# A GNN and graph-attention kernel: the first product into each mixing bank is replaced by a VectorE write

### Which function is being tuned?

```python
def gnn(node_feats, adj_matrix, w_self, w_neigh):
    s = adj_f @ node_feats[:, 0]
    neigh_term = s[:, None] * jnp.sum(w_neigh, axis=1)[None, :]
    return relu(node_feats @ w_self.T + neigh_term)

def gat(H, A, W, a_l, a_r):                     # 4 heads of 64
    mask = A + jnp.eye(n) > 0
    Wh = (H @ W).reshape(n, N_HEADS, D_K)
    sl = einsum('nhd,hd->nh', Wh, a_l)
    sr = einsum('nhd,hd->nh', Wh, a_r)
    e = leaky_relu(sl[:, :, None] + sr.T[None, :, :], 0.2)
    alpha = softmax(where(mask[:, None, :], e, -inf), axis=2)
    return elu(einsum('nhm,mhd->nhd', alpha, Wh).reshape(n, OUT_DIM))

h = relu(layernorm(x));  x = x + gnn(h, adj, ...)
h = relu(layernorm(x));  x = x + gat(h, adj, ...)
```

### What does the change do?

VectorE weighs the own rows with an instruction of their own, whose output is the pair's PSUM bank; the direct rows are weighed by a second instruction, in place as before. TensorE does the identity product for the direct rows alone and adds it and the listed products onto what stands in the bank. The wait for a free bank moves from TensorE to VectorE. Before the first pair TensorE writes each of the four banks once with a product, and VectorE waits for that in the first four pairs. The loop over dense tiles, in the first hunk, gets one more wait.

```diff
@@ -890,6 +890,7 @@
                     last = nc.tensor.matmul(p_row[:, 0:ROW], gT[0][:, c * P:(c + 1) * P], wx[:, c, :],
                                             start=(c == 0), stop=(c == DC - 1))
                 last.then_inc(d_row, 1)
+                pe.wait_ge(d_row_copied, i + 1)
             each_dense_tile(pe, products)
 
         table_step = sem("table_step")
@@ -899,6 +900,7 @@
         exp_done, mix_step, weights_spread, edge_step, weighed, direct_weighed = (
             sem(n) for n in ("exp_done", "mix_step", "weights_spread", "edge_step", "weighed", "direct_weighed"))
         mixed, low_step, res_ready, added = (sem(n) for n in ("mixed", "low_step", "res_ready", "added"))
+        banks_marked = sem("banks_marked")
         pair_no, later_pair, run_pairs = steps(RING2, PAIRS)
 
         EDGES = 2 * CHUNKS - 1
@@ -1053,11 +1055,10 @@
 
                 t = pair_no(k, r)
                 pe.wait_ge(direct_weighed, t + 1)
-                if later_pair(k):
-                    pe.wait_ge(added, t - RING2 + 1)
                 both = p_mix[r][:].rearrange("p (a d) -> p a d", a=2)
-                for j in range(ROWS):
-                    nc.tensor.matmul(both, ident[:], G[r][:, :, j, 0:D], start=(j == 0), stop=False)
+                for j in range(1, ROWS):
+                    nc.tensor.matmul(both, ident[:], G[r][:, :, j, 0:D], start=False, stop=False,
+                                     skip_group_check=True)
 
             def mix_edges(k, r):
                 pe.wait_ge(weighed, pair_no(k, r) + 1)
@@ -1065,11 +1066,17 @@
                 for a in range(2):
                     for c in range(CHUNKS):
                         last = nc.tensor.matmul(both[:, a], edges_to_rows(r, a, c), weighed_rows(k, r)[:, a + c], start=False,
-                                                stop=(a == 1 and c == CHUNKS - 1))
+                                                stop=False, skip_group_check=True)
                 last.then_inc(mixed, 1)
             pe.wait_ge(searched, TILES)
             for _ in range(40):
                 nc.tensor.matmul(p_pack[:], pack_w[:, 0, :], pack_w[:, 0:4, :], start=True, stop=True)
+            pe.wait_ge(onehot_step, TILES * OH)
+            pe.wait_ge(map_copied, TILES)
+            pe.wait_ge(upd_step, TILES * UPD)
+            pe.wait_ge(row_copied, TILES)
+            for bank in p_mix:
+                nc.tensor.matmul(bank[:], pack_w[:, 0, :], pack_w[:, 0:4, :], start=True, stop=True).then_inc(banks_marked, 1)
             run_pairs(pe, (scatter, 0), (spread, 1), (mix_direct, 1), (mix_edges, 1))
 
         def scalar_attend_tiles(act):
@@ -1175,12 +1182,21 @@
                 nc.vector.tensor_tensor(direct_w[r], pr[r][:, :, 0:ROWS, :], heads(rden[r], ROWS), ALU.mult
                                         ).then_inc(mix_step, 1)
 
+            def own_into_bank(k, r):
+                t = pair_no(k, r)
+                if not later_pair(k):
+                    dve.wait_ge(banks_marked, r + 1)
+                else:
+                    dve.wait_ge(added, t - RING2 + 1)
+                dve.wait_ge(mix_step, (t + 1) * MIX)
+                w = direct_w[r][:, :, 0, :].rearrange("p a (h o) -> p a h o", o=1).broadcast_to([P, 2, HEADS, DK])
+                nc.vector.tensor_tensor(p_mix[r][:].rearrange("p (a h k) -> p a h k", a=2, h=HEADS),
+                                        G[r][:, :, 0, 0:D].rearrange("p a (h k) -> p a h k", h=HEADS), w, ALU.mult)
+
             def weigh_direct(k, r):
-                dve.wait_ge(mix_step, (pair_no(k, r) + 1) * MIX)
-                rows_by_head = G[r][:, :, :, 0:D].rearrange("p a j d -> p (a j) d").rearrange("p n (h k) -> p n h k", h=HEADS)
-                w = direct_w[r].rearrange("p a j h -> p (a j) h").rearrange("p n (h o) -> p n h o", o=1
-                                                                            ).broadcast_to([P, 2 * ROWS, HEADS, DK])
-                nc.vector.tensor_tensor(rows_by_head, rows_by_head, w, ALU.mult).then_inc(direct_weighed, 1)
+                direct = G[r][:, :, 1, 0:D].rearrange("p a (h k) -> p a h k", h=HEADS)
+                w = direct_w[r][:, :, 1, :].rearrange("p a (h o) -> p a h o", o=1).broadcast_to([P, 2, HEADS, DK])
+                nc.vector.tensor_tensor(direct, direct, w, ALU.mult).then_inc(direct_weighed, 1)
 
             def select(k, r):
                 t = pair_no(k, r)
@@ -1217,7 +1233,8 @@
                 dve.wait_ge(low_step, t * 2 + 2)
                 nc.vector.tensor_tensor(res[r], res[r], low, ALU.subtract).then_inc(res_ready, 1)
 
-            run_pairs(dve, (place, 0), (sum_exps, 1), (score_direct, 0), (invert, 1), (add_x, 3), (weights, 1), (weigh_direct, 1),
+            run_pairs(dve, (place, 0), (sum_exps, 1), (score_direct, 0), (invert, 1), (add_x, 3), (weights, 1), (own_into_bank, 1),
+                (weigh_direct, 1),
                 (take_low, 3), (score_extra, 0), (select, 1), (mask, 0), (collapse, 1), (leaky, 0),
                 (weigh_extra, 1), (highest, 0), (shift, 0))
```

### What does the profiler show before the change?

The page is one execution under the profiler, slowest core; times in us unless marked ns, Lnnn a source line. Parts: engine busy times, 40 slices in busy tenths (PEclk is TensorE's granted clock), DMA queues, the critical chain, the costliest instruction groups (busy, mean ns, idle before and its releaser), DMA issues.

```text
span 951.1 us, 14390 instructions
## 1 busy us (share of the span) xinstructions
PE 729.7 (77%) x3611; PEld 467.6 (49%) x3612; DVE 711.3 (75%) x2972; ACT 343.2 (36%) x1225; POOL 346.5 (36%) x417
## 2 busy tenths in 40 slices
PE   1266776777677877777777788778778899999996
PEld 1034544544455444444454445444545566666664
DVE  6666777767776777677777667676775499999997
ACT  1022343334433433334334333343345144444442
POOL 1023323322332233223323322233222777777770
PEclk9989999989998999999999888998998899999999
DMA  9999999999999999999999999999921466666561
GB/s 298 409 425 418 417 422 424 423 420 422 422 422 421 422 421 419 411 416 404 414 415 409 413 407 399 417 408 409 421 101 53 134 172 173 179 176 182 172 184 66
DMA packets 67700, 321.99 MB, mean 339 GB/s; under 512 B 12984, under 2 KB 46867, under 8 KB 51232
## 3 DMA queue, kind: packets, MB, share of 16 engines
q1 hardware_dynamic: 44160, 293.88, 75.9%
q0 software_dynamic: 13056, 17.43, 7.9%
q10 hardware_dynamic: 10400, 9.74, 3.1%
HBM read 306.09 MB, written 17.07 MB: 340 GB/s over the span
## 4 chain that ended last, share of the span: by engine, by line
DMA 63%; DVE 12%; PE 10%; issue 7%; POOL 3%; SPq 2%; ACT 1%; ACTq 0%; POOLq 0%; DVEq 0%
DMA big<-in_adj_dram 61%; PE p_pack L729 9%; POOL big L1004 3%; SPq L266 2%; DVE big L1201 2%; DVE big L1218 2%; DVE big L1211 2%; DMA x_rows<-in_x_dram 1%; DMA big<-row_table,lists 1%; DVE big L1165 1%; ACT big L1095 1%; DVE big L1161 1%; DVE big L1157 1%; DVE big L1153 0%; DVE p_cnt L1192 0%
## 5 line engine op out<-in xcount | busy, mean ns | idle before, releaser
L729 PE MATMUL p_pack<-big,pack_w 128*128 128x512 fp8e5 x1024 | 282.3, 423 | 156.3 <-DMA big<-in_adj_dram 140.1
L319 POOL DMA_INDIRECT h0g<-h_table,nbr x192 | 192.1, 1000 | 474.9 <-ACT nbr L562 398.7
L729 PEld LDWEIGHTS p_pack<-big,pack_w 128*128 128x128 fp8e5 x1024 | 97.9, 102 | 294.0 <-issue 205.6
L1004 POOL DMA_INDIRECT big<-row_table,lists x144 | 144.5, 1003 | 62.3 <-issue 44.2
L390 DVE MAX8 tops<-p_pack 128x8 f32<-128x256 f32 x128 | 48.9, 424 | 130.0 <-PE p_pack L729 130.0
L530 ACT ACTIVATE nbr<-keys 128x1 uint32<-128x1 f32 x64 | 13.0, 204 | 351.3 <-DVE keys L425 351.3
L688 PE MATMUL p_u<-wselfT,big 128*128 128x256 f32 x256 | 69.0, 394 | 0.0
L714 PE MATMUL p_row<-w_gat_and_heads,big 128*128 128x264 f32 x256 | 67.7, 387 | 0.6 <-ACT rows L606 0.6
L590 ACT ACTIVATE big<-x_rows,nm,rs 128x256 f32<-128x256 f32 x64 | 38.5, 602 | 64.2 <-DVE nm L502 64.2
L1067 PE MATMUL p_u<-big 128*128 128x256 f32 x192 | 48.7, 397 | 6.3 <-DVE big L1201 6.2
L661 PEld LDWEIGHTS p_u<-beyond,mapT 128*128 128x128 f32 x256 | 45.6, 223 | 15.8 <-issue 6.1
(11 more groups left out here) (164 smaller groups left out, 1394.0 us busy)
## 6 DMA issues: line engine op xcount, KB each, us to landing
big<-in_adj_dram SPq DMA_DIRECT2D x128, 2048.0 KB, 18.4
row_table<-rows ACTq DMA_DIRECT2D x64, 132.0 KB, 9.6
big<-row_table SPq DMA_DIRECT2D x32, 264.0 KB, 3.1
x_rows<-in_x_dram SPq DMA_DIRECT2D x8, 1024.0 KB, 12.7
out_dram<-big SPq DMA_DIRECT2D x32, 256.0 KB, 2.9
h0g<-h_table,nbr POOLq DMA_INDIRECT x192, 6.3
big<-row_table,lists POOLq DMA_INDIRECT x144, 3.1
big<-in_L_gnn_w_self_dram ACTq DMA_DIRECT2D x1, 256.0 KB, 4.9
```

The costliest lines, as they stand in the source:

```text
L319: nc.gpsimd.indirect_dma_start(out=h0g[r][:, j:j + 1], out_offset=None, in_=h0_dram[:, :], in_offset=bass.IndirectOffsetOnAxis(ap=nbr[r][: ...
L729: last = nc.tensor.matmul(p_pack[:], pack_w[:, block_no, :], low_bytes(n % HALVES)[:, i, :], start=(block_no == 0), stop=(block_no == BLOC ...
L1004: nc.gpsimd.indirect_dma_start(out=dst, out_offset=None, in_=row_dram[:, :], in_offset=bass.IndirectOffsetOnAxis(ap=lists[r][:, n:n + 1], ...
```

### What were the times without the change?

| | |
|---|---|
| median of three executions | 951.9 us (950.4 to 952.82) |
| profiled execution, first to last instruction | 951.1 us, mean granted TensorE clock 0.945 |
| TensorE (PE) busy | 729.7 us, 77% |
| VectorE (DVE) busy | 711.3 us, 75% |
| ScalarE (ACT), GpSimd (POOL) busy | 343.2 us, 346.5 us |
| 0 to 714 us: DMA share, granted clock | 0.98, 0.94 |
| 761 to 926 us: PE, DVE, POOL busy, of 165 us | 156.25, 157.69, 123.19 us |
| 761 to 926 us: DMA share, granted clock | 0.65, 1.00 |

### Did it help?

Change in run time: +0.85%.

The kernel with the change takes 959.38 us (median of four, 958.41 to 962.34) against 952.05 us before. The ratio is 1.0085, 95% interval 1.0071 to 1.0100: slower by about 7.3 us, and above the forecast's range. Each ratio with its interval is an estimate of its own from the executions, and not the quotient of the two medians (here 1.0077). A profile shows one execution of a kernel.

The account below looks back on a forecast made before the run. The prediction took VectorE to set the pace in the stage of pairs; TensorE's saving counted near 0 and VectorE's addition 22 x 0.1 = 2.2 us on 952.05 us before, giving 954.0 us, range 951.0 to 959.0 us.

Parts of the forecast that it names:

- TensorE's saving is off the path, worth near 0: Stage of pairs: about 0.98 us a pair leaves TensorE, but in the shadow of VectorE's list work; path's worth near 0.
- a fall of the clock as a worse case: Stage of pairs: the granted clock, 1.00 there before, might fall as TensorE idles more; no size or chance of its own.
- 0.1 us more on VectorE a pair: VectorE's weighing, one 1024-wide instruction made two 512-wide: 0.06 us start to start, 0.14 by busy time; 0.1 with bank wait.
- GpSimd hides it in part, 22 pairs count: GpSimd's gathers set the pace at the start and near 890 us, hiding some addition; about 22 of 32 pairs, 2.2 us.
- Marking the banks is hidden: Before the first pair: marking the banks falls into TensorE's idle time ahead of the first scatter.
- The idle 0.26 us of VectorE might hang on TensorE: Steady pairs: TensorE's saving closes that idle time, 6 us over 25 pairs, hence 946 us; chance 0.11 of over 0.3% faster.

### Why the forecast of 954 us, in the range 951 to 959, was too low

**The main cause.** The change made the kernel slower by 7.3 us for two reasons of like size. A period is here the time from one pair to the next in the stage of pairs (from start to start of VectorE's weighing of the listed rows), and the listed products are the eight products by which TensorE sums these rows. First, TensorE, relieved of 0.98 us of products a pair, lost its full clock: in the profiled execution the granted clock fell to half (1.2 GHz) five times in the stage of pairs, where before it stood at full speed (2.4 GHz) from 757 us to the end of the stage. Second, VectorE, which sets the pace, got 0.14 us a pair more to do (one more instruction, one more wait). With VectorE's new program kept and TensorE's old amount of work restored by doing one product twice, the kernel took 955.5 us: 3.9 us of the loss gone. With VectorE's wait for a free bank moved to an earlier instruction besides, it took 957.0 us: 2.4 us gone. With the kernel before and one identity product simply left out, it took 956.5 us against 952.2, 4.4 us lost with VectorE untouched. The two parts, +0.39% for VectorE's program and +0.58% for TensorE's relief, add up to a little more than the whole, +0.85% (1.0071 to 1.0100); their intervals, 1.0027 to 1.0052 and 1.0041 to 1.0076, allow it. In the profiled execution the falls make about 4.9 us and VectorE's longer program 3.0 us net; by the medians of the kernels which of the two is the larger is not settled.

**"TensorE's saving is off the path, worth near 0": half right.** The identity product that was taken away did lie in the shadow of VectorE's work; the wait of the listed products for VectorE's weighed rows grew from 0.25 to 1.24 us and no period became shorter. These rows of the waits (who waited for whom, us in total, times, longest), over 761 to 950 us of the kernel after, add up to 36.3 us; before it was 8.4 us.

```profile
PE p_u L1068 <- DVE big L1217: 27.9, 23, 1.4
PE p_row L1068 <- DVE big L1217: 8.4, 7, 1.2
```

But relieving TensorE is not free. This is the step that failed: the forecast said "the saving only lengthens that wait" and took the price of the wait as zero. It named a fall of the clock as a worse case, gave it no time, and kept it out of the sum. Of the 5.4 us between forecast and measurement the falls are 4.9 us in the profiled execution. The profile after prices it: a listed group of 1.99 us takes 3.62 us at half clock, and 1.12 us of that reaches the end (a period of 7.29 instead of 6.17 us), since TensorE had 1.24 us of slack and the products of the next pair that stand behind it come late. Four such periods are 4.5 us; the fifth fall comes among the last pairs and makes the last period 6.30 us for 5.78, some 0.4 us beyond what VectorE added.

That the missing work brought the clock down is shown by the runs on either side. Busy 94 to 95% (before), 93% (before, with VectorE's instruction split) or 92 to 93% (the product doubled) of the steady stretch, TensorE kept the full clock through it; busy 79 to 81%, it lost it again and again, with VectorE's program changed or not. Each is one profiled execution. The idle time ahead of the listed products in an ordinary pair was 1.24 us. Work and idle time changed together in these runs, so whether the idle time or the smaller amount of work decides is not shown, nor why some pairs are hit and the others not. Waits of this length are not needed for a fall: in the profiled execution with the product doubled the clock fell once near the start, with TensorE's waits just before it 0.36 and 0.30 us, behind a gather for which VectorE had waited 0.98 us. The Trainium skill, "TensorE: Matmul & The Clock Gate", section "A second HAM failure mode: psum-queue depth-cycling", describes a kernel whose TensorE idles briefly but often between groups of matmuls and swings between half and full clock. The trace of the changed kernel agrees: full and half clock alternate, and the longest of the waits in the rows above is 1.4 us.

**"0.1 us more on VectorE a pair": mis-sized.** The forecast had 0.06 us from start to start, 0.14 us from busy times, and took 0.1. Measured: 6.17 against 6.03 us, 0.14 us. Splitting one instruction of 1024 elements into two of 512 makes 0.06 us of it; the kernel before with only that split has a period of 6.09 us and takes 954.0 us, 1.8 us more. The rest comes with one more semaphore wait, ahead of an instruction that has one already; the trace then shows an instruction of its own for it in VectorE's queue. With the wait put ahead of an earlier instruction, its 0.07 us went along (0.28 us became 0.21 at the one place, 0.12 became 0.19 at the other), and the period was 6.18 us. The destination in PSUM costs nothing that can be seen. The Trainium skill, "VectorE: DVE Perf Modes", section "The TRN2 errata — SBUF-src ops pay a fixed extra latency per instruction", says that a large instruction pays a latency once and small ones pay it each time, and has a fixed 58 cycles at 0.96 GHz for SBUF operands; that makes 0.06 us, an estimate from the page's figure. The step from 1.14 to 1.20 us in the traces agrees with it, and so do the start-to-start distances, 1.14 us for 1024 and 0.60 us for 512 elements, although one operand of these instructions, the weights, lies in PSUM.

**"GpSimd hides it in part, 22 pairs count": not borne out.** All 31 periods were lengthened: 31 x 0.14 = 4.3 us. Against that the profiled execution had a shorter first period (7.40 us for 7.88) and lost less to late gathers (one period of 6.39 us, for 6.39 and 6.54 us before), together some 1.3 us, which leaves 3.0 us. That lies at the places the forecast named and is of the size it gave (ten pairs at 0.1 us), but it is not shown to be GpSimd hiding the addition, for these places vary from kernel to kernel whatever was added. With the product doubled and the bank wait moved, the first period (7.90 us) and the late ones (6.54 and 6.59 us) were as long as before, nothing was hidden, and the stage took 4.4 us more; with only a product left out the first period was 6.80 us. The two kernels with VectorE's new program and TensorE's doubled product stand 3.3 and 4.8 us above the kernel before; in the first of them some 1.2 us is two long periods at the start, where the clock was lower too. So VectorE's net part lies between about 2 and 4.8 us, and the forecast's 2.2 us at the low edge of that.

**"Marking the banks is hidden": right.** The four products are over at 742.7 us, and the first scatter starts at 743.48 us, when VectorE has placed the rows, after TensorE has waited 0.77 us for them.

**"The idle 0.26 us of VectorE might hang on TensorE": not so.** With TensorE relieved alone the ordinary period stayed at 6.03 us.

### What carries over to other kernels?

Before work is taken off an engine that is not the bottleneck, ask what its idle time will do: here the stretch in which TensorE was 95% busy stood at full clock, and at 80% it fell to half clock again and again, and one slow group then lengthened the path. Where the relieved engine is TensorE, harmless products can keep it busy, as the doubled one did here. A saving so large that a half-speed group still fits into the slack might serve too, but was not tried; here a group of 1.99 us had 1.24 us of slack and needed 1.63 us more, with further groups behind it. On the engine that sets the pace count instructions and waits, not elements: the same 1024 elements in two instructions and with one more wait cost 0.14 us more.

### What did the runs show of the hardware that was not expected?

- A wait on a semaphore whose value was reached long before cost VectorE 0.07 us: from the start before it to the bank write it was 0.28 us with the wait and 0.21 us without, and the instruction to which the wait was moved came 0.07 us later instead. At the place that has two waits, the trace shows an EVENT_SEMAPHORE of 21 ns, and none where there is one; from the fifth pair on VectorE itself had raised the value waited for about two periods earlier.
- A VectorE write of 512 elements a partition into a PSUM bank took 0.70 us, and the same operation in place in SBUF 0.68 us; from start to start both hold the engine 0.60 us in the median.
- The granted clock fell for about 3.5 us at a time while TensorE was busy 79 to 81% around it. The mean clock of the whole span does not show this: it is 0.929 with the change and 0.931 with the product doubled.
